# A table of up products by heads scored in the order of layer 1

## The edit

A table is indexed by the number of `SA` steps already placed, 0 to 16. While fewer up products have been placed than it says, their stream is tried ahead of all others; else the ranks are as before. Nothing else is edited, but every engine's order in layer 1 and the numbers of the banks follow from that list.

```diff
+UPS_BY_HEADS = (0, 0, 0, 0, 1, 2, 3, 3, 4, 5, 6, 6, 6, 6, 6, 6, 6)
...
-        for rank, stream in enumerate(streams):
+        heads_scored = sum(1 for x in orders.get("pe", []) if x[0] == "SA")
+        ahead = [ups] if ups and NM - len(ups) < UPS_BY_HEADS[heads_scored] else []
+        ranked = ahead + streams
+        for rank, stream in enumerate(ranked):
...
         at, rank, s = best
-        streams[rank].pop(0)
+        ranked[rank].pop(0)
```

## The computation

```python
for expert, weights in enumerate(experts):     # 32 experts of width 96, top 4 of each token
    gu = x @ gu_w.T
    gate, up = gu[:, :96], gu[:, 96:]
    h = silu(gate) * up
    acc = acc + w_e[:, None] * (h @ dn_w.T)
out0 = sigmoid(x @ sg.T) * ((silu(x @ shared_gate.T) * (x @ shared_up.T)) @ shared_down.T)
x = x + attention(xn) + acc                    # attention: 16 heads, values of width 128
```

## Baseline

| what | value |
|---|---|
| time, median of 3 runs | 408.44 us (407.97 to 409.84) |
| the profiled execution's own time | 408.57 us |
| its span, first to last instruction | 406.7 us |
| TensorE matmuls busy | 373.9 us (92%) |
| VectorE, ScalarE, GpSimd busy | 252.4, 188.0, 58.5 us |
| matmuls busy from 280 to 407 us | 120.8 of 127 us |

### Profiler output for the unedited kernel

One profiled execution on the slowest core, in us unless ns is written; L12 is line 12 of the kernel. 1 busy time (PEld: TensorE's weight loads), 2 busy tenths in 40 slices (PEclk: granted clock), 3 DMA queues, 4 the chain that ended last, 5 costly groups with the idle time before them and its releaser, 6 DMA issues. The chain is left out here.

```text
span 406.7 us, 6868 instructions; the slowest of 8 cores (402.1 to 406.7 us)
## 1 busy us (share of the span) xinstructions
PE 373.9 (92%) x2614; PEld 254.8 (63%) x2614; DVE 252.4 (62%) x532; ACT 188.0 (46%) x361; POOL 58.5 (14%) x48
## 2 busy tenths in 40 slices
PE   0397998999999999999998898999999998999996
PEld 0276887877545545545457684785665886576774
DVE  2949996788888777763027868984273545346152
ACT  1242671147757767756643361766232361332111
POOL 0334404420000000000002062470000130000000
PEclk9998998999999999999999999999999999999999
DMA  7914653300230220200913334635220243604161
GB/s 202 321 41 107 215 170 107 107 3 9 73 79 29 55 79 10 74 1 4 334 39 123 131 85 175 194 73 149 93 99 5 70 133 98 244 1 154 41 195 53
DMA packets 17433, 42.46 MB, mean 104 GB/s; under 512 B 4444, under 2 KB 7020, under 8 KB 17144
## 3 DMA queue, kind: packets, MB, share of 16 engines
q1 hardware_dynamic: 17400, 42.02, 33.4%
HBM read 33.09 MB, written 4.33 MB: 92 GB/s over the span
## 5 line engine op out<-in xcount | busy, mean ns | idle before, releaser
L878 DVE TENSOR_REDUCE b_maxes<-bank 128x2 f32<-128x1024 f32 (+2 forms) x96 | 87.0, 952 | 21.7 <-PE bank L933 13.9
L849 ACT ACTIVATE work<-bank 128x512 f32<-128x512 f32 x125 | 69.0, 596 | 40.0 <-PE bank L933 30.7
L1035 PE MATMUL bank<-work,v_all 128*32 128x512 f32 (+3 forms) x336 | 40.2, 495 | 0.0
L1910 POOL TENSOR_TENSOR d_wk_lo<-wk_raw,spare 128x1024 fp32r<-128x1024 f32 x4 | 9.7, 2426 | 153.0 <-DVE acc L270 135.6
L1946 PE MATMUL bank<-xT_hi,spare 128*128 128x512 f32 x64 | 26.3, 411 | 1.6 <-DVE xT_lo L1557 1.6
L1980 PE MATMUL bank<-work,xqT 128*128 128x384 f32 (+1 forms) x80 | 25.8, 468 | 0.2 <-DVEq L1896 0.2
L1011 PE MATMUL bank<-xT_hi,xT_lo 50*128 50x512 f32 (+3 forms) x120 | 25.6, 426 | 0.2 <-ACT work L849 0.2
L1834 DVE CUSTOM_DVE_ANT_0 work<-bank,work 128x512 f32<-128x512 f32 x24 | 16.3, 689 | 14.6 <-PE bank L2031 9.4
L1946 PE MATMUL bank<-xT_hi,d_wk_lo 128*128 128x512 f32 x64 | 25.2, 394 | 0.0
L1946 PE MATMUL bank<-xT_lo,spare 128*128 128x512 f32 x64 | 25.2, 393 | 0.0
L2047 PE MATMUL bank<-heads,acc 128*128 128x512 f32 (+3 forms) x64 | 24.1, 519 | 0.8 <-DVE d_pT_tail L1855 0.8
(11 more groups left out here) (209 smaller groups left out, 815.2 us busy)
## 6 DMA issues: line engine op xcount, KB each, us to landing
work<-in_gu SPq DMA_DIRECT2D x8, 768.0 KB, 5.8
work<-in_down SPq DMA_DIRECT2D x8, 384.0 KB, 4.3
wk_raw<-in_w_k SPq DMA_DIRECT2D x4, 512.0 KB, 4.8
work<-in_w_q SPq DMA_DIRECT2D x4, 512.0 KB, 8.6
work<-in_w_v SPq DMA_DIRECT2D x4, 512.0 KB, 3.8
work<-x SPq DMA_DIRECT2D x32, 64.0 KB, 2.0
work<-in_w_o SPq DMA_DIRECT2D x4, 512.0 KB, 4.6
v_all<-x SPq DMA_DIRECT2D x28, 64.0 KB, 2.0
```

Source lines behind the costliest of these rows:

```text
L849: nc.scalar.activation(probs(head, n), bank[:, E_BANK + t % 3, :], ACT.Exp, scale=SCALE0).then_inc(exped, 1)
L878: last = nc.vector.tensor_reduce(maxes[:, p % 2, c, :, i], bank[:, first:first + 2, col:col + w], AX_X, ALU.max, negate=True)
L1035: last = nc.tensor.matmul(bank[32 * h:32 * h + 32, values_bank(g, c), first - c * CH:end - c * CH], v_all[:, j, g * GH + h, :], src, start ...
```

## Measured

Change in run time: -0.74%.

The kernel with the table takes 405.61 us (median of 6 runs, 404.92 to 406.54) against 408.61 us for the kernel before, measured beside it. The ratio is 0.9926, with a 95% interval of 0.9903 to 0.9948: faster by 0.7%, 3.0 us.

What follows compares the result with a forecast made beforehand. The prediction took TensorE to bound the kernel from 280 us to the end. Hidden waits of 1.2 to 2 us, less some 0.5 us at the tail, made about 1.1 us off 408.4: 407.3 us, range 403.8 to 410.8 us.

Steps and rivals of the forecast that it cites:

- The prediction's first step: Second half of layer 1: TensorE bounds, no instruction added or removed, so gains come only from TensorE's small idle time.
- The second step: Layer 1: six of ten up products placed by ten scored heads; about four move from last 75 us to 280-320 us.
- the term for hidden waits: TensorE, layer 1: two or three of four down-product waits (2.2 us together), perhaps a mixing product's 0.8 us: 1.2 to 2 us off.
- The term for the tail: Kernel's end: fewer products left to fill between the last heads' softmax, mixing and output; some 0.5 us given back.
- The prediction's way to a slower kernel: Kernel's end: fillers run out, last output product's additions and copies between mixing, values and output stand bare; some 3 us, 410.5 us.
- The likeliest of its three outcomes: Whole kernel: time within 0.5% of before, chance 0.43; faster by over 0.5% had 0.35, slower by over 0.5% 0.22.

## Review

### Why the prediction was right in its mechanism and short in its size

The main cause: in the kernel before, four of the experts' down products stood on TensorE's list directly behind the transpose of their own hidden units (bare pairs). There TensorE had to wait for ScalarE's copy. A pair cost 1.06 us from transpose to down product against 0.33 us with other work between, and with the slower start of the down product 0.84 us in all. The table spread the up products, and with them the transposes and down products, among the heads' steps, so that no pair is bare any more. The four pairs had cost 3.2 us together; the gain is 3.0 us, with smaller terms of both signs beside them. With other work put between three of the pairs in the kernel before, without the table, its time went from 409.07 to 407.03 us. With four down products put directly behind their transposes in the changed kernel, table and all, it took 410.0 us.

- The prediction's first step was that TensorE bounds layer 1 and that the change only moves instructions, so that a gain can come from TensorE's idle time alone. That was right. It ran 2614 matmuls before and after, and all of the 3.0 us lie in layer 1: from its transposes to the end of the span the median core took 178.5 us before and 175.4 us after.
- The second step was that six up products are placed by the time ten heads are scored, and that four of them, with their transposes and down products, come to run between 280 and 320 us. For the up products that was right: the sixth ran at 318.83 us, where before the third began only at 333.47 us. Their down products came in part later, the last three only at 334 to 342 us. The prediction gave the early place no worth of its own, and no run contradicts that: with all up products late and three pairs and the mixing product's wait mended by hand, the kernel took 405.15 us, against 405.61 us with the table.
- The step that missed is the size of the term for hidden waits: 1.2 to 2 us, for two or three of the down products' four waits and perhaps the 0.8 us that a mixing product waited. All four went, the mixing product's too, and one of 0.3 us came. By the prediction's own rows all of these waits make 2.2 + 0.8 = 3.0 us. And each was priced by the idle column, at most 0.57 us, where a pair costs 0.84 us from start to start. The four pairs make 3.2 us and the mixing product's wait 0.8 to 0.9 us. With only the mixing product's wait removed from the kernel before, that same stretch shrank by 0.8 us.
- The term for the tail was too small, and it had the right cause. The forecast gave back 0.5 us at the end of the kernel; it is 0.9 us. The last output product is now the last but one step of TensorE, and its four additions on VectorE run beyond TensorE's end, so that the final addition starts 0.9 us after it. The prediction's way to a slower kernel, 410.5 us, was this together with bare waits for the copies between mixing, values and output. Those did not come: the last up product stands between mixing and values, and a down product between values and output.
- The sum by what was measured, each term from start to start: 3.2 us for the pairs, 0.9 us for the mixing product and 0.4 us for a wait of one up product, less 0.6 us for the one new wait and 0.9 us at the end, makes 3.0 us. The forecast gain was 1.1 us. That 405.6 us fell inside the range of 403.8 to 410.8 us says little, since the range is more than twice as wide as the gain. The likeliest of its three outcomes, a time within 0.5% of before, did not come true.

### What to carry to other kernels

On an engine that works through a fixed list, look for neighbours of which the second needs the first by way of another engine: product, copy, product. Price such a pair from start to start against the same instruction with independent work behind it, and not by the idle column, which here showed two thirds of it. In these runs an output product, an up product or a head's step did equally well as cover where it was long enough. Four transposes of 0.44 us in all were not long enough: 0.29 us of idle time was left behind them. So before moving large pieces of work between phases, try exchanging two entries.

### What the runs showed of the hardware

The idle column understates a bare dependence on TensorE in this kernel: 0.57 us shown, 0.84 us paid. Three transposes hold TensorE for 0.33 us when other work follows, and their bars reach 0.49 us. The down product behind a wait takes 1.40 us to its successor, and 1.29 us without one. The Trainium skill, page "TensorE: Matmul & The Clock Gate", section "Step-by-step: what each phase is for", says that in a stream a matmul's drain overlaps the fill of the next, and that a single one can't hide it. The 0.11 us more behind a wait go the same way; that the drain is their cause no run here shows.

A step that is moved uncovers what it stood between: with four down products moved up to their transposes, an output product that had one of them ahead of it as cover waited 0.78 us for VectorE's copy of the values.
